# Shared-expert work placed batch by batch behind the routing of a mixture-of-experts layer, in place of five units spread over every batch

### What does this kernel compute?

```python
scores = softmax(xt @ gate_w.T)
_, idx = top_k(scores + gate_b, 2)
comb = (take(scores, idx)[..., None] * one_hot(idx, 8)).sum(1)
def body(acc, p):                       # over the 8 experts
    h = swiglu((xt @ ew1 + eb1) * (xt @ ew3 + eb3))
    return (acc + ce[:, None] * (h @ ew2 + eb2), None)
shared = swiglu((xt @ sw1 + sb1) * (xt @ sw3 + sb3)) @ sw2 + sb2
return routed + shared
# swiglu: g, l = even, odd columns; min(g, 7) * sigmoid(1.702 g) * (clip(l, -7, 7) + 1)
```

### What was edited?

The units go by batch. With `LAG` = 3 the routing of batches 0 to 2 has no shared work in it, and that of batch b from 3 on has all eight units of batch b - 3 (3, 3 and 2 between its steps) and its down product at its end. Again 40 units are inside the loop and 24 behind it, now with each down product right behind its batch's units. VectorE's order follows. SyncE issues all 71 clearing stores and the slot-number store before the loads of batches 2 to 7.

```diff
--- before.py
+++ after.py
@@ -547,8 +547,6 @@
         SH = SLOTS - 1
         N_CONST = 13
         SHARED_U = BATCH * NU
-        FILL = (2, 2, 1)
-        FILLED = sum(FILL)
 
         @block.sync
         def _(sp):
@@ -570,20 +568,14 @@
 
             load_expert(E, SH, ws_loaded)
             sp.wait_ge(zero_set, 1)
-
-            def clear_blocks(n0, n1):
-                for n in range(n0, n1):
-                    sp.dma_start(xs_d[n * BLK:(n + 1) * BLK, 0:DEST], blank[:, :]).then_inc(zeroed, 16)
-
-            share = NB // (BATCH - 1)
-            clear_blocks(0, share)
+            for n in range(NB):
+                sp.dma_start(xs_d[n * BLK:(n + 1) * BLK, 0:DEST], blank[:, :]).then_inc(zeroed, 16)
             sp.wait_ge(c_loaded, 16 * N_CONST)
             sp.dma_start(xs_d[:, DEST:DEST + 1].rearrange("(n p) c -> p n c", p=P), dest[:, 2 * NT:2 * NT + NB].bitcast(F32).unsqueeze(2),
                          allow_slow_non_contiguous=True).then_inc(zeroed, 16)
             for b in range(2, BATCH):
                 sp.wait_ge(acc0, b - 1)
                 sp.dma_start(xin[:, b % 2, :, :], tok(x_in, b)).then_inc(x_loaded[b % 2], 16)
-                clear_blocks((b - 1) * share, b * share if b < BATCH - 1 else NB)
 
             sp.wait_ge(eid_ready, 1)
             rows = lambda t, j: t[bass.ds(j * BLK, BLK), :].rearrange("(t p) d -> p t d", p=P)
@@ -704,16 +696,14 @@
                                   start=True, stop=True)
                 m.then_inc(b2_ready, 1)
 
-            def units(first, last):
-                for u in range(first, last):
-                    i, n = u // NU, u % NU
+            def up(i, first, last):
+                if i == 0 and first == 0:
+                    pe.wait_ge(ws_loaded, 64)
+                if first == 0:
+                    pe.wait_ge(xT_ready, i + 1)
+                for n in range(first, last):
                     c, part = n // 2, n % 2
-                    if u == 0:
-                        pe.wait_ge(ws_loaded, 64)
-                    if n == 0:
-                        pe.wait_ge(xT_ready, i + 1)
-                    if n == 2 and i:
-                        down(i - 1)
+                    u = i * NU + n
                     if u >= 2:
                         pe.wait_ge(prod_ready, u - 1)
                     for w, bank in ((w1[SH], 2 * (n % 2)), (w3[SH], 2 * (n % 2) + 1)):
@@ -733,25 +723,26 @@
                 m.then_inc(down_ready, 1)
 
             for b in range(BATCH):
-                u = b * FILLED
                 hidden(b)
-                if b == 0:
-                    logits(b)
-                    units(u, u + FILL[0] + FILL[1])
-                else:
-                    units(u, u + FILL[0])
-                    logits(b)
-                    units(u + FILL[0], u + FILL[0] + FILL[1])
+                if b >= LAG:
+                    up(b - LAG, 0, 3)
+                logits(b)
+                if b >= LAG:
+                    up(b - LAG, 3, 6)
                 turn(b)
-                units(u + FILL[0] + FILL[1], u + FILLED)
+                if b >= LAG:
+                    up(b - LAG, 6, NU)
                 bias2(b)
+                if b >= LAG:
+                    down(b - LAG)
             pe.wait_ge(both_ready, 1)
             pe.wait_ge(acc0, BATCH)
             for x in range(2):
                 m = pe.matmul(ps[:, 6 + x, 0:E * NT], lower[:, x, :], both[:, :, :], start=True, stop=True)
             m.then_inc(prefix_p, 1)
-            units(BATCH * FILLED, SHARED_U)
-            down(BATCH - 1)
+            for i in range(BATCH - LAG, BATCH):
+                up(i, 0, NU)
+                down(i)
 
             pe.wait_ge(pos_ready, 1)
 
@@ -867,11 +858,11 @@
                 act.wait_ge(g_ready, q + 1)
                 act.activation(gs[:, 0:SEQ], gm[:, 0:SEQ], ACT.Sigmoid, scale=ALPHA).then_inc(sg_ready, 1)
 
-            def units(first, last):
-                for u in range(first, last):
-                    i, n = u // NU, u % NU
-                    if u == 0:
-                        act.wait_ge(ws_loaded, 64)
+            def up(i, first, last):
+                if i == 0 and first == 0:
+                    act.wait_ge(ws_loaded, 64)
+                for n in range(first, last):
+                    u = i * NU + n
                     act.wait_ge(up_ready, u + 1)
                     if u >= 2:
                         act.wait_ge(prod_ready, u - 1)
@@ -881,15 +872,17 @@
                         sig(i * HT + n // 2)
 
             for b in range(BATCH):
-                u = b * FILLED
                 hidden(b)
-                if b:
-                    units(u, u + FILL[0])
+                if b >= LAG:
+                    up(b - LAG, 0, 3)
                 exps(b)
-                units(u + (FILL[0] if b else 0), u + FILL[0] + FILL[1])
+                if b >= LAG:
+                    up(b - LAG, 3, 6)
                 turn(b)
-                units(u + FILL[0] + FILL[1], u + FILLED)
-            units(BATCH * FILLED, SHARED_U)
+                if b >= LAG:
+                    up(b - LAG, 6, NU)
+            for i in range(BATCH - LAG, BATCH):
+                up(i, 0, NU)
 
             def turn_block(j, sx):
                 act.wait_ge(xbTp, j + 1)
@@ -1016,18 +1009,15 @@
                                          op0=ALU.add, op1=ALU.mult).then_inc(prod_ready, 1)
                 dve.wait_ge(prod_ready, u + 1)
 
-            def units(first, last):
-                for u in range(first, last):
-                    i, n = u // NU, u % NU
-                    if u == 0:
-                        dve.wait_ge(ws_loaded, 64)
-                    if n == 0:
-                        link2.start(i)
-                    unit(u, n, i * HT + n // 2, ps[:, 2 * (n % 2) + 1, :], b13[SH], hid[:, i % 2, n // 2, :], SEQ)
-                    if n == NU - 1:
-                        link2.end()
-                    if n == 2 and i:
-                        down(i - 1)
+            def up(i, first, last):
+                if i == 0 and first == 0:
+                    dve.wait_ge(ws_loaded, 64)
+                if first == 0:
+                    link2.start(i)
+                for n in range(first, last):
+                    unit(i * NU + n, n, i * HT + n // 2, ps[:, 2 * (n % 2) + 1, :], b13[SH], hid[:, i % 2, n // 2, :], SEQ)
+                if last == NU:
+                    link2.end()
 
             def unit(u, n, q, in0, b3, out, width):
                 if n % 2 == 0:
@@ -1043,7 +1033,6 @@
                 dve.tensor_tensor(out, gl[:, 0:width], gs[:, 0:width], ALU.mult).then_inc(hid_ready, 1)
 
             def down(i):
-                dve.wait_ge(acc0, i + 1)
                 dve.wait_ge(down_ready, i + 1)
                 m = dve.tensor_tensor(acc[:, i * TT:(i + 1) * TT, :], acc[:, i * TT:(i + 1) * TT, :],
                                       ps[:, 4:6, :].rearrange("p a (t d) -> p (a t) d", d=DIM), ALU.add)
@@ -1051,17 +1040,20 @@
 
             norm(0)
             for b in range(BATCH):
-                u = b * FILLED
-                if b:
-                    units(u, u + FILL[0])
+                if b >= LAG:
+                    up(b - LAG, 0, 3)
                 shift(b)
-                if b:
-                    units(u + FILL[0], u + FILL[0] + 1)
+                if b >= LAG:
+                    up(b - LAG, 3, 5)
                 route(b)
                 if b + 1 < BATCH:
                     norm(b + 1)
-                units(u + (FILL[0] + 1 if b else 0), u + FILLED)
+                if b >= LAG:
+                    up(b - LAG, 5, NU)
                 begin(b)
+                if b >= LAG:
+                    dve.wait_ge(acc0, b - LAG + 1)
+                    down(b - LAG)
 
             place_ = Chain(dve, s3, 14)
             place_.start(0)
```

### Where does the old version spend its time?

One profiled execution on the slowest core, in us unless ns is written; L12 is line 12 of the kernel. 1 busy time (PEld: TensorE's weight loads), 2 busy tenths in 40 slices (PEclk: granted clock), 3 DMA queues, 4 the chain that ended last, 5 costly groups with the idle time before them and its releaser, 6 DMA issues. The chain is left out here.

```text
span 3501.0 us, 47719 instructions
## 1 busy us (share of the span) xinstructions
PE 2946.7 (84%) x17546; PEld 2202.9 (63%) x17546; DVE 2385.5 (68%) x5793; ACT 1277.3 (36%) x2469; POOL 186.4 (5%) x181
## 2 busy tenths in 40 slices
PE   4999968889999999964879788797979787488887
PEld 2656544545899999961466656575756677355554
DVE  6877725554677777775777878787878774354542
ACT  2343312222344444431444444434354441133332
POOL 0000000006101011000000000000000000000000
PEclk8999988999999999987889898898989886689988
DMA  2000042113799998964111111111111100100000
GB/s 68 13 25 19 7 76 64 43 45 126 245 323 317 323 319 316 325 234 138 63 37 37 37 37 40 34 40 34 63 45 41 37 16 1 64 13 25 13 19 13
DMA packets 203643, 326.78 MB, mean 93 GB/s; under 512 B 37449, under 2 KB 157522, under 8 KB 202258
## 3 DMA queue, kind: packets, MB, share of 16 engines
q1 hardware_dynamic: 196930, 305.97, 26.4%
q0 software_dynamic: 6480, 17.77, 1.3%
HBM read 275.18 MB, written 48.50 MB: 92 GB/s over the span
## 5 line engine op out<-in xcount | busy, mean ns | idle before, releaser
L776 PE MATMUL ex_ps<-ex_xbT,ex_w 128*128 128x128 f32 x4544 | 530.8, 275 | 0.8 <-issue 0.5
L776 PEld LDWEIGHTS ex_ps<-ex_xbT,ex_w 128*128 128x128 f32 x4544 | 524.2, 192 | 4.8 <-issue 0.7
L1393 PE MATMUL de_ps<-de_hT,de_w 128*128 128x512 f32 x640 | 313.4, 635 | 23.9 <-DMA de_w<-in_w_kqv_dram 18.8
L903 ACT ACTIVATE ex_t<-ex_ps,ex_b 128x128 f32<-128x128 f32 x568 | 208.5, 367 | 335.7 <-PE ex_ps L776 317.7
L721 PE MATMUL ex_ps<-ex_xT,ex_w 128*128 128x512 f32 x512 | 240.5, 626 | 1.3 <-DVE ex_gm L1015 1.3
L1015 DVE SCALAR_TENSOR_TENSOR ex_gl<-ex_ps,ex_b,ex_t 128x128 f32<-128x128 f32 (+1 forms) x316 | 123.7, 391 | 151.0 <-ACT ex_t L878 79.1
L1393 PEld LDWEIGHTS de_ps<-de_hT,de_w 128*128 128x128 f32 x640 | 123.2, 203 | 150.9 <-issue 143.0
L1590 PE MATMUL de_ps<-de_qx,de_kx 128*128 128x128 f32 x512 | 81.3, 327 | 120.9 <-ACT de_qx L1657 120.9
L721 PEld LDWEIGHTS ex_ps<-ex_xT,ex_w 128*128 128x128 f32 x512 | 102.6, 205 | 120.3 <-issue 117.3
L1015 DVE SCALAR_TENSOR_TENSOR ex_gm<-ex_ps,ex_b,ex_t 128x128 f32<-128x128 f32 (+1 forms) x316 | 121.8, 385 | 78.7 <-ACT ex_t L878 77.4
L1590 PEld LDWEIGHTS de_ps<-de_qx,de_kx 128*128 128x128 f32 x512 | 75.9, 237 | 148.5 <-ACT de_qx L1657 122.8
(11 more groups left out here) (382 smaller groups left out, 5632.6 us busy)
## 6 DMA issues: line engine op xcount, KB each, us to landing
ex_w<-in_w_all_dram SPq DMA_DIRECT2D x144, 1024.0 KB, 6.4
ex_w<-in_w_all_dram SPq DMA_DIRECT2D x72, 512.0 KB, 8.8
de_w<-in_w_kqv_dram SPq DMA_DIRECT2D x80, 256.0 KB, 2.9
de_ab<-alpha_d SPq DMA_DIRECT2D x8, 2048.0 KB, 7.2
ex_xb<-ex_xs_d SPq DMA_DIRECT2D x71, 129.0 KB
ex_xs_d<-ex_blank SPq DMA_DIRECT2D x71, 128.5 KB, 5.2
ex_w<-ex_y_d SPq DMA_DIRECT2D x16, 512.0 KB, 6.2
mx_xin<-in_x_dram SPq DMA_DIRECT2D x8, 512.0 KB, 3.9
```

The costliest lines, as they stand in the source:

```text
L776: m = pe.matmul(ps[:, n % 4, x * BLK:(x + 1) * BLK], w[:, k, part * HID + c * P:part * HID + (c + 1) * P], xbT[sx][:, k, :], start=(k == 0 ...
L903: act.activation(t1[:, n % 2, 0:BLK], ps[:, n % 4, 0:BLK], ACT.Identity, bias=b13[s][:, 0, n:n + 1]).then_inc(t1_ready, 1)
L1393: m = pe.matmul(ps[:, n % 2, :], w[:, g % SLOTS, k, n % 2 * P:(n % 2 + 1) * P], hT[:, k, :], start=(k == 0), stop=(k == KT - 1))
```

### How long did it take before?

| what | value |
|---|---|
| median of three runs | 3479.87 us |
| profiled execution, its own time | 3502.84 us |
| its span | 3501.0 us |
| TensorE busy, share of the span | 2946.7 us, 84% |
| VectorE busy | 2385.5 us, 68% |
| ScalarE busy | 1277.3 us, 36% |
| mean granted TensorE clock | 0.906 |
| granted clock, 527 to 760 us, windows of 38 or 39 us | 0.83 to 0.93 |
| granted clock, 790 to 880 us | 1.00 |
| small TensorE steps of one batch at full clock: L683, L690, L697, L703 | 1.94, 1.85, 0.60, 1.99 us |
| 503 to 760 us, TensorE waits for `acc` of the batch before | 21.8 us, 7 times |
| 503 to 760 us, TensorE waits for the picked weights | 10.7 us, 5 times |

### What was predicted before the run?

It took TensorE's work plus a VectorE chain in each batch as the bound. The loop's 52 + 24 + 234 = 310 us against 273 gave +37, the tail +2: 3519 us, range 3490 to 3532.

### What happened to the run time?

The edit cost 1.4% of the run time.

The changed kernel takes 3530.34 us in the median (3528.34 to 3532.61, four runs) against 3479.65 us before (now the median of four runs): a ratio of 1.0136, interval 1.0097 to 1.0174. It is slower by 51 us. The profiled execution of after took 3537.61 us, 7 us above its median; that of before took 3502.84 us, 23 us above its own. From the first block of routed rows to the end it is 2589.3 us after (3535.8 - 946.52) and 2608.4 us before (3501.0 - 892.57), though the change leaves these stages alone. So the two traces are compared by stretches and not by their spans.

What follows compares the result with a forecast made beforehand.

Steps and rivals of the forecast that it cites:

- three batches without filler: Batches 0 to 2 of the routing loop run as the bare chain, 17.4 us each, 52 us for three.
- the held load: In the loop, the load of batch 2, queued behind the stores, lands near 554 us, stalling VectorE 24 us.
- the dense batches: Batches 3 to 7 of the routing loop: 41.1 us of work plus 5.7 us of waits, 46.8 each, 234 us.
- the tail: Behind the prefix matmul: three more waits replace the spread order, against one down product less, +2 us.
- The share of the slot-number store in that stall: In the loop, this store takes 19.8 us to land, near 550 us, with the load of batch 2 queued behind it.
- The three waits: In batches 3 to 7: routing 1.6, the eighth unit's buffer 2.4, last gate product before the down product 1.7 us.
- The waits that were named: Behind the loop: two more waits for the last gate product and one for the placement chain.
- The strongest way to the other side: In the loop, batch 2's load isn't held and dense batches hide waits: 24 and some 28 us off, about 3467 us.

### Why was the prediction right, and which sizes were off?

It said 3519 us, slower by more than 1%; it took 3530.34 us, inside the range of 3490 to 3532 and near its upper end. The direction held, and so did the main mechanisms: three batches without filler, a load held behind stores, dense batches that still wait. Three terms were too small: the held load, the dense batches and the tail. The clock behind the waits had no term.

The main cause is the order of the DMA work. All 71 clearing stores and the slot-number store were put ahead of the input load of batch 2, just as the units between the first steps, which had hidden such delays, were taken away. VectorE waited 29.4 us for that load, and with the clearing stores alone spread out again the kernel took 3503.48 us, 26.9 of the 51 us less. The same stores put first in the kernel before cost only 7 us (3486.55), because the shared units in its first two batches keep VectorE from wanting the load until 553.65 us instead of 529.85.

The second cause, the other 24 us, is the order of the units and of the down products. Three batches with no shared work run as a bare chain of 17.4 us each, at a granted TensorE clock of 0.50; the five dense ones have more work than the chain needs covered, and they still wait. How the 24 us divide depends on what is changed first. With the stores in shares as before, the units by batch and the down products where they had been, the kernel took 3496.25 us, 17.4 us more than before, which leaves 7.2 us for the down products' place. With the stores in shares, the units and the loop's down products as changed, and two down products behind the loop put two units later, it took 3489.4 us, 14.1 us less than 3503.48, which leaves 10.1 us for the rest. Either way the parts add up to the whole by arithmetic, so that their sum is no check. As far as the traces show, the two splits differ because a late down product saves its wait behind the loop, while inside it one at the end of a batch covers the wait for the residual sum: TensorE waited 4.2 us for that sum with the down products at the ends and 15.3 us with them two units later.

Point by point:

- Three thin batches of 17.4 us: right, 17.35 and 17.36 us for the two with no late load.
- The load of batch 2 lands near 554 us and costs 24 us: the mechanism was right, the size too small, 29.4 us. Part of it is a slip: stores issued until 533 us, 19.8 us for the slot-number store and 4 us for the load make 557 us, and a stall of 28 us from 529. The 71 issues were scaled up from one burst of ten that took 5.07 us, so 36 us; they took 41.69 us. The burst that stood in front of the loop before, where the change puts all 71, took 5.82 us, which gives 41.3 us:

```profile
496.67 5.82 SPq L576 DMA_DIRECT2D ex_xs_d<-ex_blank  x10
```

- The share of the slot-number store in that stall was overrated. By the same sum the load would have landed near 537 us without it, for a stall of 8 us; with that store moved behind the input loads the wait was still 22.7 us and the kernel took 3526.23 us.
- Dense batches of 46.8 us: (821.37 - 583.52) / 5 = 47.6 us. The three waits were forecast at 1.6, 2.4 and 1.7 us and measured at 1.53, 2.28 and 1.56 us. What was left out is the clock behind them: in some batches a unit took 5.40 us instead of 3.70 behind such a wait, or a down product 10.2 us instead of 7.2. Two batches without this took 45.5 us, one with both 50.2 us. That the mean came within 0.8 us is partly luck. The table ahead of the change gives 1.94 us for the eight transposes (L683) as a time at full clock, but it belongs to a granted clock of 0.50; in the dense batches of the changed kernel, granted 1.00, they took 1.04 us. So the work of a dense batch is 40.2 us and not 41.1, and this 0.9 us hid part of the clock's cost.
- The tail, +2 us: it was +7.0 us (125.2 against 118.1). The waits that were named came (3.34 us for the placement; 3.62, 3.48 and 3.48 us for the gate product, against one of 3.66 before). The clock behind them was again missing: the three down products took 7.17, 8.86 and 9.97 us, so two of them ran in part at the lower clock. In the kernel with the stores spread again, two of them put two units later lost their waits and their slow stretches, and the tail fell from 126.2 to 113.4 us.
- The strongest way to the other side, that the load isn't held and that the dense batches hide their waits, came true in neither half: the load took 19.6 us to land where the median of the input loads is 4.4 us. The Trainium skill, "DMA: Bandwidth & Descriptors", section "Queues, rings and completion order", says that on each DMA engine the descriptors of a queue are consumed in the order of its ring. By that rule a load issued behind unfinished stores starts behind them, and the trace agrees.

### What carries over to other kernels?

A store that nobody waits for isn't free when it is issued ahead of a load that somebody waits for: look up when the load is wanted, not how many bytes there are. Filler is worth most where the chain has none: five units in each of eight batches beat none in three and eight in five, at the same total, by 10 to 17 us here. A product that needs another engine's last result can be put a step or two later, where its wait is gone; two such moves behind the loop saved 14.1 us. First look at which other wait it covers where it stands: in the loop the down product at the end of a batch covered one of 2.8 us.

### What did the runs show of the hardware?

- Issuing the 71 clearing stores (128.5 KB each) in a row took 41.69, 45.01 and 45.55 us, 0.59 to 0.64 us each. In seven bursts they took 38.6 us in all in the kernel before and 40.8 us with the changed unit order, 0.51 to 0.67 us each from burst to burst. Why these differ was not tried.
- The slot-number store moves 35.5 KB and took 18.0 us to land behind the other stores, and 17.4 us when it was issued at 716 us, long after them. So most of the time is its own and not the queue's. In the windows of after between 544 and 552 us the DMA share (second last column) was 1.82 and 1.39 at 23 and 2 GB/s:

```profile
544.00:548.00 4.00, 0.00 (x0) 0.00 (x0) 0.00 (x0) 0.00 (x0) 0.00 (x0) 0.50 1.82 23
548.00:552.00 4.00, 0.00 (x0) 0.00 (x0) 0.00 (x0) 0.00 (x0) 0.00 (x0) 0.50 1.39 2
```

- A wait of 1.5 to 3.6 us was followed by full-speed work in some batches and by a granted clock at the lower level for part of the time in others, so equal waits cost unequal amounts. Two down products of after, both behind a wait of 1.56 us, were granted 0.69 and 1.00:

```profile
625.60:635.70 10.10, 10.09 (x33) 8.32 (x34) 1.09 (x1) 0.00 (x0) 0.00 (x0) 0.69 0.18 54
674.10:681.10 7.00, 6.99 (x32) 6.14 (x33) 1.09 (x1) 0.00 (x0) 0.00 (x0) 1.00 0.26 77
```
